# Banded attention in a fused block: new orders on three engines and other banks for half of the batches

## The diff under test

Four things. In TensorE's queue the scores of batch 3 stand ahead of the projection of batch 0, the values of batch 0 ahead of the last stacking, and the turns of batches 2 and 3 are drawn forward; the queues of ScalarE and VectorE get an order to match. The values, heads and projections of batches 2 and 3 move from banks 6 and 7 to 2 and 3 and to 4 and 5, where the scores are. The windows of the values are made in three parts (batches 0 and 1, batch 2, batch 3) in banks 7, 6 and 5, each with one high and one low copy in place of two by halves of the partitions. The last projection of the cross attention goes from bank 6 to 7.

```diff
+        VALUES = ((7, 0, 2), (6, 2, 3), (5, 3, 4))
+        HEADS = (6, 6, 2, 4)
...
-                if g == 1:
-                    pe.wait_ge(s["v_lo"], 1)
...
-            def value_windows(pair):
-
-                if pair == 1:
-                    pe.wait_ge(s["k_stacked"], 5)
-                for k in range(2):
+            def value_windows(part):
+
+                bank, start, stop = VALUES[part]
+                if part == 1:
+                    pe.wait_ge(s["oT_copied"], 2 * B + 1)
+                if part == 2:
+                    pe.wait_ge(s["a_sub"], B)
+                for k in range(stop - start):
                     for j in range(4):
                         for r in range(0, 128, 64):
                             c = 256 * k + 64 * j
-                            mm = pe.matmul(ps[r:r + 64, 7, c:c + 64], xTw[:, 2 * pair + k, 32 * j:32 * j + 64],
+                            mm = pe.matmul(ps[r:r + 64, bank, c:c + 64], xTw[:, start + k, 32 * j:32 * j + 64],
                                            aw[:, 2, r:r + 64], start=True, stop=True)
                 mm.then_inc(s["v_fill"], 1)
...
             def stack_last():
 
+                pe.wait_ge(s["a_oc"], 1)
...
             def local_values(b):
                 pe.wait_ge(s["a_trc"], b + 1)
                 if b == 0:
-                    pe.wait_ge(s["q_stacked"], 5)
                     pe.wait_ge(s["v_lo"], 2)
+                    pe.wait_ge(s["qk_32"], 4)
+                elif b == 1:
+                    pe.wait_ge(s["a_x2"], 1)
+                elif b == 2:
+                    pe.wait_ge(s["a_sub"], B)
                 else:
-                    pe.wait_ge(s["a_x2"], b)
+                    pe.wait_ge(s["v_lo"], 3)
                 for k in range(8):
                     for a, w in ((0, 0), (0, 1), (1, 0)):
                         for r in range(2):
                             own = slice(64 * r, 64 * r + 64)
-                            mm = pe.matmul(ps[:, 6 + r, 36 * k:36 * k + 36], paT[a][own, b % 2, 128 * k:128 * k + 128],
+                            mm = pe.matmul(ps[:, HEADS[b] + r, 36 * k:36 * k + 36], paT[a][own, b % 2, 128 * k:128 * k + 128],
                                            vw[own, w, b, :, k, :], start=a + w == 0, stop=a == 1, skip_group_check=True)
                 mm.then_inc(s["a_pv"], 1)
 
             def local_heads(b):
                 pe.wait_ge(s["a_o"], b + 1)
-                pe.transpose(ps[:, 6, 384:512], oa, ident[:]).then_inc(s["a_oT"], 1)
+                if b == 0:
+                    pe.wait_ge(s["q_stacked"], 5)
+                pe.transpose(ps[:, HEADS[b], 384:512], oa, ident[:]).then_inc(s["a_oT"], 1)
 
             def local_project(b):
                 pe.wait_ge(s["a_oTc"], b + 1)
-                pe.matmul(ps[:, 7, 384:512], oaT, aw[:, 3, :], start=True, stop=True).then_inc(s["a_y"], 1)
+                if b == 0:
+                    pe.wait_ge(s["k_stacked"], 5)
+                pe.matmul(ps[:, HEADS[b] + 1, 384:512], oaT, aw[:, 3, :], start=True, stop=True).then_inc(s["a_y"], 1)
...
             value_windows(0)
             stack_first(range(2, 4))
+            value_windows(1)
             local_scores(0)
-            project(B - 1, UB)
+            pe.wait_ge(s["v_lo"], 1)
+            project(B - 1)
             local_scores(1)
             local_turn(0)
+            pe.wait_ge(s["v_lo"], 2)
             turn_norm(0, 1)
             query_key(1)
             local_scores(2)
+            local_values(0)
+            local_turn(1)
             stack_last()
-            local_turn(1)
-            value_windows(1)
-            local_values(0)
             local_heads(0)
+            local_scores(3)
             local_project(0)
-            local_scores(3)
+            local_turn(2)
             local_values(1)
-            local_turn(2)
+            value_windows(2)
+            local_turn(3)
             local_heads(1)
+            local_values(2)
             local_project(1)
-            local_values(2)
-            local_turn(3)
             local_heads(2)
+            local_values(3)
             local_project(2)
-            local_values(3)
             local_heads(3)
             local_project(3)
...
+            def values_high(part):
+                bank, start, stop = VALUES[part]
+                act.wait_ge(s["v_fill"], part + 1)
+                copy(vw[:, 0, start:stop, :, :, 0:DK],
+                     ps[:, bank, 0:256 * (stop - start)].rearrange("p (b j k d) -> p b j k d", b=stop - start, j=4, d=DK)
+                     ).then_inc(s["v_hi"], 1)
...
             def local_out(b):
                 act.wait_ge(s["a_pv"], b + 1)
-                o = ps[:, 6:8, 0:288].rearrange("p a (k j d) -> p a k j d", k=8, j=4)
+                if b >= 1:
+                    act.wait_ge(s["a_o"], b)
+                o = ps[:, HEADS[b]:HEADS[b] + 2, 0:288].rearrange("p a (k j d) -> p a k j d", k=8, j=4)
...
             act.wait_ge(s["nb_done"], 1)
@@ -1133,26 +1149,27 @@
             stacked_queries(1)
             turned(B - 1, 1)
             stacked_queries(2)
+            stacked_queries(3)
             values_high(0)
-            stacked_queries(3)
+            values_high(1)
             local_exp(0)
             local_high(0)
             turned_rows(1)
             biased(1)
             local_exp(1)
+            local_out(0)
+            local_high(1)
             act.wait_ge(s["qk_fill"], 9)
             copy(qs[:, :, 384:512], ps[:, 6, :].rearrange("p (g n) -> p g n", g=4)).then_inc(s["q_stacked"], 1)
-            local_high(1)
-            values_high(1)
             local_exp(2)
-            local_out(0)
             local_turned(0)
+            local_high(2)
             local_exp(3)
+            values_high(2)
             local_out(1)
-            local_high(2)
+            local_high(3)
             local_turned(1)
             local_out(2)
-            local_high(3)
             local_turned(2)
             local_out(3)
             local_turned(3)
...
+            def values_low(part):
+                bank, start, stop = VALUES[part]
+                dve.wait_ge(s["v_hi"], part + 1)
+                dve.tensor_tensor(vw[:, 1, start:stop, :, :, 0:DK],
+                                  ps[:, bank, 0:256 * (stop - start)].rearrange("p (b j k d) -> p b j k d", b=stop - start, j=4, d=DK),
+                                  vw[:, 0, start:stop, :, :, 0:DK], ALU.subtract).then_inc(s["v_lo"], 1)
...
+                dve.tensor_tensor(xs[:, b, :], ps[:, HEADS[b] + 1, 384:512], xs[:, b, :], ALU.add).then_inc(s["a_x2"], 1)
...
             split_query_key(0)
             normalise(B - 1, 1)
             stacked_keys()
+            values_low(0)
             local_least(0)
-            residual(B - 1, UB)
+            values_low(1)
+            residual(B - 1)
             dve.wait_ge(s["x1_done"], B + 1)
             moments(xs, GROUPS[1])
-            values_low(0)
             rows(xs, 2, GROUPS[1]).then_inc(s["lat_ready"], 1)
             local_least(1)
             local_low(0)
             split_query_key(1)
             local_least(2)
+            local_norm(0)
             dve.wait_ge(s["qk_fill"], 10)
             dve.tensor_copy(ks[:, :, B - 1, 16:144], ps[:, 7, :].rearrange("p (g n) -> p g n", g=4)
                             ).then_inc(s["k_stacked"], 1)
             local_low(1)
-            values_low(1)
-            local_norm(0)
             local_residual(0)
             local_least(3)
+            local_low(2)
+            values_low(2)
             local_norm(1)
+            local_low(3)
             local_residual(1)
-            local_low(2)
             local_norm(2)
             local_residual(2)
-            local_low(3)
             local_norm(3)
```

More of the change, by code:

```diff
@@ L1126, in local_turned @@
                     act.wait_ge(s["a_y"], b)
-                copy(oaT, ps[:, 6, 384:512]).then_inc(s["a_oTc"], 1)
+                copy(oaT, ps[:, HEADS[b], 384:512]).then_inc(s["a_oTc"], 1)
             turned_rows(0)
@@ L1499, in local_residual @@
                     dve.wait_ge(s["xb_done"], 1)
-                dve.tensor_tensor(xs[:, b, :], ps[:, 7, 384:512], xs[:, b, :], ALU.add).then_inc(s["a_x2"], 1)
+                dve.tensor_tensor(xs[:, b, :], ps[:, HEADS[b] + 1, 384:512], xs[:, b, :], ALU.add).then_inc(s["a_x2"], 1)
             split_query_key(0)
```

## The computation

```python
H, dk = (16, 8)
q, k, v = (proj(W, b) for W, b in ((Wq, bq), (Wk, bk), (Wv, bv)))   # of layernorm(x)
scores = jnp.einsum('bhqd,bhkd->bhqk', q, k) / np.sqrt(dk)
local = jnp.abs(idx[:, None] - idx[None, :]) <= WINDOW // 2          # WINDOW = 32
scores = jnp.where(local[None, None], scores, -1e9)
attn = jax.nn.softmax(scores, axis=-1)
out = jnp.einsum('bhqk,bhkd->bhqd', attn, v)
return out.transpose(0, 2, 1, 3).reshape(B, S, D) @ Wo + bo
```

## Baseline

| what | before |
| --- | --- |
| median of 3 runs | 315.93 us (315.55 to 320.99) |
| the profiled execution: its time, its span | 316.38 us, 314.5 us |
| TensorE, VectorE, ScalarE, GpSimd busy in the span | 257.8, 221.9, 135.7, 125.4 us |
| granted clock in 234 to 242, 242 to 246, 246 to 250 | 1.00, 0.61, 0.93 |
| granted clock in 250 to 280, 280 to 290 | 0.50, 0.81 |
| first values of the banded attention start | 250.27 us |
| minimum (L1474) and subtraction (L1477) of one batch, VectorE | 1.22 and 1.22 us |
| exponential (L1107), ScalarE | 1.06 us |
| transposed heads (L858), projection (L862), TensorE | 0.48, 0.79 us |
| residual (L1500), reciprocal and product (L1489, L1492), VectorE | 0.29, 0.25 and 0.29 us |
| copy of the last keys (L1516), VectorE | 0.68 us |

### Profiler output for the unedited kernel

How to read it: one execution, slowest core, us unless ns; L and a number is a source line. 1 busy time by engine, 2 the same in 40 slices (tenths; PEclk the granted TensorE clock), 3 DMA queues, 4 the chain that set the end, 5 groups by cost and what they waited for, 6 DMA issues and landing times.

```text
span 314.5 us, 7177 instructions
## 1 busy us (share of the span) xinstructions
PE 257.8 (82%) x2271; PEld 140.8 (45%) x2271; DVE 221.9 (71%) x374; ACT 135.7 (43%) x217; POOL 125.4 (40%) x200
## 2 busy tenths in 40 slices
PE   3999668676878889999999999998786674469994
PEld 2645223543444434456445544463465553233553
DVE  6589789789896876766765747466859643359984
ACT  1467659200202065744545554554435524324541
POOL 3737787709910044433544354436204000012551
PEclk9999989789796999999999999999999755559999
DMA  6400010070000002000000000000000000000000
GB/s 188 147 3 17 17 35 0 1 278 0 4 0 2 0 4 46 2 2 2 0 0 0 0 0 2 0 2 0 1 3 4 0 2 2 0 0 2 0 3 33
DMA packets 5706, 6.33 MB, mean 20 GB/s; under 512 B 1584, under 2 KB 4784, under 8 KB 5552
## 3 DMA queue, kind: packets, MB, share of 16 engines
q1 hardware_dynamic: 5536, 5.98, 6.0%
q10 hardware_dynamic: 144, 0.00, 0.0%
HBM read 5.65 MB, written 0.26 MB: 19 GB/s over the span
## 4 chain that ended last, share of the span: by engine, by line
PE 44%; DVE 26%; issue 9%; POOL 9%; ACT 6%; DMA 2%; DVEq 1%; POOLq 1%; SPq 0%; ACTq 0%
PE ps L612 4%; DVE reg L1372 4%; POOL reg L419 4%; PE ps L615 3%; PE ps L668 3%; DVE reg L1401 3%; PE ps L710 3%; ACT qq L979 3%; PE ps L530 3%; PE ps L532 3%; PE ps L531 3%; PE ps L712 2%; PE ps L711 2%; DVE qq L1279 2%; DVE reg L1407 2%
## 5 line engine op out<-in xcount | busy, mean ns | idle before, releaser
L419 POOL CAST reg<-reg 128x512 f16<-128x512 f32 x64 | 48.9, 767 | 80.9 <-PE ps L712 49.9
L1401 DVE TENSOR_TENSOR reg<-reg 128x512 f16<-128x512 f32 x64 | 44.7, 712 | 33.4 <-POOL reg L419 33.4
L979 ACT ACTIVATE qq<-ps 128x1024 f16<-128x1024 f32 (+7 forms) x55 | 32.1, 606 | 29.3 <-PE ps L852 7.9
L1031 ACT ACTIVATE reg<-ps,reg 128x512 f32<-128x512 f32 x48 | 31.5, 686 | 23.5 <-DVE reg L1401 17.8
L979 ACT ACTIVATE reg<-ps 128x1024 f16<-128x1024 f32 (+2 forms) x24 | 18.1, 754 | 45.7 <-PE ps L581 33.3
L1372 DVE TENSOR_REDUCE reg<-ps 128x1024 f32 x24 | 28.6, 1221 | 7.1 <-PE ps L615 6.7
L612 PE MATMUL ps<-zcT,qq 128*128 x96 | 22.4, 322 | 7.7 <-DVE reg L1372 3.6
L1036 ACT ACTIVATE reg<-ps 128x1024 f16<-128x1024 f32 x16 | 16.4, 1023 | 17.6 <-PE ps L668 15.0
L1407 DVE SCALAR_TENSOR_TENSOR reg<-ps,reg 128x1024 f16<-128x1024 f32 x16 | 19.5, 1221 | 6.1 <-ACT reg L1036 6.1
L424 POOL TENSOR_TENSOR rsl<-rsl,neghalf 128x3 f32<-128x3 f32 (+1 forms) x4 | 2.8, 708 | 52.0 <-DVE rsl L1218 52.0
L615 PE MATMUL ps<-mkb,identb 128*128 128x512 bf16 x48 | 21.9, 455 | 0.0
(11 more groups left out here) (241 smaller groups left out, 563.0 us busy)
## 6 DMA issues: line engine op xcount, KB each, us to landing
reg<-in_L_ffn_w SPq DMA_DIRECT2D x1, 2112.0 KB, 7.8
raw<-in_ctx SPq DMA_DIRECT2D x6, 128.0 KB, 2.2
reg<-in_L_xattn_Wkv SPq DMA_DIRECT2D x2, 256.0 KB, 4.7
reg<-in_L_xattn_Wq SPq DMA_DIRECT2D x1, 512.0 KB, 5.9
reg<-in_L_xattn_Wkv SPq DMA_DIRECT2D x1, 512.0 KB, 6.8
wo_s<-in_L_xattn_Wout SPq DMA_DIRECT2D x1, 512.0 KB, 8.0
xs<-in_x SPq DMA_DIRECT2D x1, 256.0 KB, 4.6
qq<-reg SPq DMA_DIRECT2D x16, 4.0 KB, 1.8
```

What stands on the lines that cost most here:

```text
L419: pool.tensor_copy(ph[:, k, :], p32[:, k, :]).then_inc(s["p_hi"], 1)
L979: return act.activation(o, i, ACT.Copy)
L1031: act.activation(p32[:, k, :], ps[:, k, :], ACT.Exp, bias=bias, scale=XSCALE).then_inc(s["exp_done"], 1)
L1401: dve.tensor_tensor(pl[:, k, :], p32[:, k, :], ph[:, k, :], ALU.subtract).then_inc(s["p_ready"], 1)
```

## Expected

The prediction took a chain of handovers between TensorE, VectorE and ScalarE, none full, as the bound. Gains of 6.4 and 4.3 us sum to 10.7; less 1.7 given back, 315.9 - 9.0 is 306.9 us, range 303.5 to 310.5.

## On the chip

Faster: a run takes 4.6% less time than it did.

The changed kernel takes 300.63 us (median of 4 runs, 300.34 to 301.61). The kernel before had 317.41 us over 4 runs by then (315.55 to 320.99). The ratio is 0.9536, 95% interval 0.9489 to 0.9584: faster by 4.2 to 5.1%. It is taken from the fast runs alone, so it is not the quotient of the two medians. The span of the profiled execution fell from 314.5 to 298.5 us.

A forecast was written before the change was run, and what follows sets the result against it.

The forecast's parts named there:

- the reason given for one of the waits: Before the change, batch 3's values wait for batch 2's residual, as both use banks 6 and 7; last division ends 273.81.
- The sum of the order: In the stage where three engines hand batches on, shorter waits gain 6.4 us and 4.3 us, together 10.7 us.
- 6.4 up to the end of the last scores: Front of the stage: batch 3's scores end near 249.8 instead of 256.25, a gain of 6.4 us.
- 4.3 behind them: From batch 3's scores to the last division: 13.3 us instead of 17.6, a gain of 4.3 us.
- the 1.7 us that I gave back: Across the stage: 1.7 us taken off the 10.7 us gain for handovers set to nothing and collisions in the queues.
- The clock stays at half through this stage, so I add nothing for it: TensorE's granted clock, 0.50 in this stage before, was claimed to stay at half after the change; nothing added.

## Review

### Why the prediction missed on the good side

306.9 us (303.5 to 310.5) was forecast, and 300.63 us came. The gain was 15 to 17 us by the medians, and 9.0 were forecast. The direction, the place and most of the mechanism were right: a chain of waits through three engines that the new orders shorten. Wrong were the clock, which was held to stay at half, and the reason given for one of the waits.

**Main cause.** The changed orders take waits out of one chain that runs through three engines in turn. From the last reciprocal of the cross attention to the last reciprocal of the banded attention the kernel before needs 46.26 us and the changed one 31.84. When the kernel before had its clock held at full by idle matmuls, that stretch still took 43.13 us; so about 11.3 us of the 14.4 are orders, banks and windows, and about 3.1 us are clock.

**Where the order gains.** Three parts showed themselves one by one. With only the later part of the stage reordered and given its own banks, the stage took 40.92 us (5.3 gained, 310.93 us in all). With the value windows made early and in parts too, it took 35.53 (5.4 more, 304.85 us in all): before, the values of batch 0 stood behind the windows of batches 2 and 3 and their high and low copies in all three queues. With the last stacking behind batch 0's copies and the last scores ahead of batch 0's projection as well, it took 31.84 (3.7 more). Each of the three holds what the clock did in it, and the second also the smaller work of the window copies: VectorE splits the low parts in 1.54 us, before in 2.78.

**The sum of the order was nearly right.** I summed 10.7 us from durations: 6.4 up to the end of the last scores, and 4.3 behind them. With the old kernel's clock held at full, the difference was 11.3 us. The part from the last minimum to the end of the last product had 12.2 us in the sum; in the kernel with only the later part reordered, whose clock was 0.50 there as the sum assumed, it took 12.44. Waits that I set to nothing did come. Timeline of the changed kernel:

```profile
242.12 1.07 PE L814 MATMUL ps<-qq,reg 128*128 128x128 f16 x16 [0.23 <-ACT qq L994]
...
243.65 0.68 DVE L1532 CAST qq<-ps 128x512 f16<-128x512 f32 x1
...
251.85 0.33 PE L868 MATMUL ps<-ident,qq 128*128 128x128 f32 x1 [0.73 <-DVE qq L1506]
```

The last stacking (L814) waits 0.23 us for ScalarE's copies. The copy of the last keys (L1532) starts 0.46 us behind its end, because batch 0's division stands ahead of it in VectorE's queue, and the last scores come 1.25 us behind the stacking, where the sum had 0.7. The heads of batch 1 (L868) wait 0.73 us for batch 1's division. Together that is 0.23 + 0.55 + 0.73 = 1.5 us, near the 1.7 us that I gave back for handovers and queue collisions. In the kernel with only the later part reordered the third was not there: at half clock the turn ahead of these heads is 0.9 us longer and covers it.

**The step that failed: "The clock stays at half through this stage, so I add nothing for it".** I used the costs of the half clock (1.2 GHz) for the new order too. But the clock was full in the changed kernel until 254, through most of this stage. Idle matmuls in TensorE's gaps kept it at 1.00 in the old kernel, and the change fills some of the same gaps with work. Stretches of the kernel before (length, busy PE, PEld, DVE, ACT, POOL, granted clock, DMA):

```profile
238.00:240.00 2.00, 1.04 (x8) 0.62 (x6) 1.94 (x3) 1.19 (x2) 1.12 (x1) 1.00 0.00 0
240.00:241.00 1.00, 0.55 (x4) 0.36 (x4) 0.97 (x2) 0.62 (x2) 0.94 (x3) 1.00 0.00 0
241.00:242.00 1.00, 0.54 (x7) 0.33 (x8) 1.00 (x2) 0.65 (x1) 0.71 (x1) 1.00 0.00 0
242.00:243.00 1.00, 0.70 (x66) 0.57 (x66) 0.97 (x4) 0.41 (x1) 0.00 (x0) 0.95 0.00 0
243.00:244.00 1.00, 1.00 (x10) 1.00 (x11) 0.97 (x3) 0.00 (x0) 0.00 (x0) 0.50 0.08 16
```

and of the changed kernel:

```profile
238.00:240.00 2.00, 1.56 (x72) 1.14 (x71) 2.00 (x3) 1.57 (x3) 1.32 (x1) 1.00 0.00 0
240.00:241.00 1.00, 1.00 (x69) 0.92 (x57) 0.93 (x5) 0.09 (x1) 0.00 (x0) 1.00 0.06 16
241.00:242.00 1.00, 0.89 (x8) 0.65 (x6) 0.99 (x1) 0.96 (x4) 0.00 (x0) 1.00 0.00 0
242.00:243.00 1.00, 0.88 (x16) 0.88 (x16) 0.97 (x1) 0.98 (x2) 0.00 (x0) 1.00 0.00 0
```

Before, TensorE is busy for about half of 238 to 242, and its clock is at half from 243 on, just as the stacking and a turn come (1.89 and 1.86 us). In the changed kernel batch 0's values fill that gap, the clock stays at 1.00 until 254, and stacking and turns take 1.07 and 1.04 to 1.09 us. That batch 0's values are what held the clock here is not shown: with the separate banks alone and the old orders, the clock was full here as well in the one execution profiled (stacking 1.08 us, turn 1.04), and fell later.

The miss inside the stage is 14.4 - 10.7 = 3.7 us, and it can be followed along the chain:

| stretch of the chain | forecast | measured |
| --- | --- | --- |
| head of the stage to the start of batch 0's values | 15.7 | 14.7 |
| to the end of the last stacking | 4.6 | 3.1 |
| to the start of the last scores | 0.7 | 1.25 |
| the last scores | 1.8 | 1.2 |
| to the last minimum | 1.1 | 0.7 |
| to the end of the last product | 12.2 | 11.5 |

The terms that the full clock made too large come to 4.1 us: the two turns on the chain 0.9 each, the stacking 0.8, the last scores 0.6, and values, heads and projection together 0.9. Another 1.1 us is no clock: batch 0's values start that much earlier. Of it 0.5 is the first minimum (6.24 us behind the head of the stage, before 6.73), since ScalarE now copies the last stacked queries ahead of the value windows, and 0.5 the second minimum, since VectorE has 0.42 us of the windows' low parts ahead of it instead of 1.39; both are read from the traces and were not tried by themselves. The waits above take 1.5 back: 4.1 + 1.1 - 1.5 = 3.7 us. So the 1.7 us given back were about right, and it was the clock, and beside it the earlier start, that carried the time out of the range. What the clock is worth depends on the order it is measured in: 3.1 us by holding it in the old order, 4.1 us of terms in the new one, of which 0.7 went into a wait. What half the clock would have cost in the new order was not measured whole; in the kernel with only the later part reordered, at 0.50, that part took 11.86 us against 10.95.

The Trainium skill, "TensorE: Matmul & The Clock Gate", Part 1, says that the array's default is the half rate and that its own activity releases the full one. The trace agrees: the same eight transposes take 1.97 us at 0.50 granted and 1.06 us at 1.00, and matmuls whose results nobody reads kept the old kernel at 1.00.

**The banks.** The prediction said that before, batch 3's values wait for batch 2's residual because both use banks 6 and 7. That is not the wait that ended last: the values at 271.09 are released by their own low part on VectorE (1.52 us idle), which stands behind that residual in VectorE's queue. So it took the new order for the banks to be worth anything: with one pair of banks in the new order the kernel took 305.27 us and the part behind the last scores 3.4 us longer; with the separate banks in the old order it took 315.57 us, no change. The Trainium skill, "PSUM — Partial Sum Buffer", "PSUM bank collisions raise a hardware error", says that the engines must not be in one bank and partition at the same time, and that accesses are to be guarded with semaphores by bank. The wait of batch 3's windows, in bank 5, for the last subtraction is such a guard (TensorE is idle for 1.19 us ahead of them); no run here shows a collision.

**The rest, 1.55 us of the span, is not the change.** The mark at the head of the stage came at 226.97 before and 225.42 after, and in the five other kernels anywhere from 224.66 to 227.62, with the same code ahead of it. With the one profile of before I could not tell this, and it fell on the good side in the pair compared: that part was luck. Without it the profiled spans would differ by 14.4 us, and 300.63 + 1.55 = 302.2 us would still lie below the forecast range.

### What to carry to other kernels

In a chain that passes through several in-order queues, look for work that stands in the chain only by its place in a queue, and move it. Here that was a batch of windows, a batch of scores and a batch's values. A separate buffer pays only when the order lets someone use it: the same banks were worth nothing in the old order (back half 16.98 us with either) and 3.4 us in the new one. When two reasons could hold an instruction back, look at which of them released it. And when a change closes TensorE's gaps, do not carry the old clock over: look at the granted clock beside the busy time in the stretch ahead of each fall, and price the matmuls behind a gap that the change fills at both clocks. Here the difference was 4.1 us on a chain of 31.8.

### What was not expected of the hardware

- In these runs the same instructions did not fix where the clock falls. The kernel with the banks alone issues the same work as the kernel before up to batch 0's values, yet its clock fell about 24 us after the mark at the head of the stage, and that of the kernel before 16 us after it. Stretches of the kernel with the banks alone, in the same columns:

```profile
242.00:246.00 4.00, 1.76 (x38) 1.39 (x36) 3.22 (x5) 1.70 (x3) 0.00 (x0) 1.00 0.00 0
246.00:248.00 2.00, 0.53 (x42) 0.56 (x44) 1.31 (x2) 1.57 (x2) 0.00 (x0) 1.00 0.00 0
248.00:250.00 2.00, 0.25 (x20) 0.14 (x11) 0.48 (x2) 1.13 (x4) 0.00 (x0) 0.58 0.00 0
```

  TensorE is busy for 2.3 of the 6 us from 242 to 248 at a clock of 1.00, less than the half ahead of the fall in the kernel before, so idle time alone does not tell when it falls. With the later fall the front half was 0.6 us shorter. In the runs of the kernel before beside the experiments, the two with a mean granted clock of 0.926 over the span took 314.22 and 314.41 us, and those with 0.900 or 0.901 took 315.95 to 318.15. The Trainium skill, "TensorE: Matmul & The Clock Gate", Part 1, says that the monitor's counting runs free of the kernel's start, which would give such a spread; no run here shows the counting itself.
- The part ahead of the stage varies by 3 us between executions (224.66 to 227.62), while the part behind it does not: 41.24 to 41.49 us in all seven kernels, and the clock is at 0.50 for at least 5 us of it in each. What varies ahead was not followed up.
